# TensorE: the output projection of two slots back, moved from the slot's end to behind z's projection

## The diff under test

TensorE's `out_proj` of slot s-2, with the wait on `wo_ready` that goes with it, is issued right behind `z_proj` of slot s, ahead of the q/k products, the sums and the mix product. No instruction, operand, buffer or semaphore is added or taken away, and no other engine's program changes.

```diff
--- before.py
+++ after.py
@@ -874,6 +874,10 @@
                     if j < NV:
                         pe.wait_ge(wvz_ready, i * 4 + (2, 4)[j])
                     z_proj(s, v, c * CH)
+                    if s >= NV:
+                        if j in (2, 3):
+                            pe.wait_ge(wo_ready, i * NV + j - 1)
+                        out_proj(s - NV, v, v)
                     done = half_of(i, j, n_qk, n_before)
                     if done and done[1] == 1:
                         pe.wait_ge(ms_ready, max(s // NV - 1, 0))
@@ -888,10 +892,6 @@
                     if j == NU - NV:
                         pe.wait_ge(ld_mix_end, (i + 1) * (16 * QB * NV))
                     apply_mix(s, v, c * CH)
-                    if s >= NV:
-                        if j in (2, 3):
-                            pe.wait_ge(wo_ready, i * NV + j - 1)
-                        out_proj(s - NV, v, v)
 
                 for j in range(NU):
                     slot(j)
```

## What the kernel has to compute

```python
x = x + attn(cond(x))                       # attn: gated delta rule, 16 q/k heads, 32 v heads of 128
x = x + ffn(lora(x))                        # ffn: silu(x W1) * (x W3), Hadamard, W2
# inside attn, for each v head, tokens in sequences of 32:
v = silu(conv(x @ W_v)); z = x @ W_z        # conv: 4 taps along the tokens
o = scan of state = state*decay + k (x) ((v - k.state)*beta);  o = q.state
y = o * silu(z)
y = y * rsqrt(mean(y*y) + 1e-6) * norm_w
out += y @ W_out[head]
```

## Where the time went without the edit

| what | us |
|---|---|
| median of 3 runs | 2461.44 |
| profiled execution: its own time | 2458.59 |
| profiled execution: span of the trace | 2456.8 |
| TensorE matmul busy | 2364.1 (96%) |
| VectorE busy | 1908.6 (78%) |
| GpSimd busy | 1785.7 (73%) |
| ScalarE busy | 1414.0 (58%) |
| chain that ended last: TensorE's share | 93% |
| start of TensorE's first matmul in one odd slot without q/k half, and in the next slot | 2064.52, 2070.05 |
| VectorE's adds to `acc`, 600 to 1800 us: idle before them until `rstd` | 24.7 |

### Its profile

How to read it: one execution, slowest core, us unless ns; L and a number is a source line. 1 busy time by engine, 2 the same in 40 slices (tenths; PEclk the granted TensorE clock), 3 DMA queues, 4 the chain that set the end, 5 groups by cost and what they waited for, 6 DMA issues and landing times.

```text
span 2456.8 us, 70811 instructions
## 1 busy us (share of the span) xinstructions
PE 2364.1 (96%) x29120; PEld 2047.3 (83%) x29120; DVE 1908.6 (78%) x3293; ACT 1414.0 (58%) x2644; POOL 1785.7 (73%) x1696
## 2 busy tenths in 40 slices
PE   6758999999999999999999999999999999999999
PEld 5547888888888888888888888888888888788888
DVE  5676898888898989898989888888888888642222
ACT  5745666666666666666666666666665554423232
POOL 2587988898888888888888888797978971432322
PEclk9878999999999999999999999999999999999999
DMA  4212112112121212121212121212121111000000
GB/s 129 58 33 65 52 37 61 30 50 41 50 41 50 40 50 41 50 41 50 41 50 41 50 41 50 41 50 41 46 40 44 32 36 64 1 9 17 9 17 18
DMA packets 238865, 105.02 MB, mean 43 GB/s; under 512 B 218080, under 2 KB 227040, under 8 KB 234080
## 3 DMA queue, kind: packets, MB, share of 16 engines
q1 hardware_dynamic: 170832, 83.13, 12.6%
q10 hardware_dynamic: 67584, 17.05, 3.0%
q0 software_dynamic: 144, 0.52, 0.1%
HBM read 61.08 MB, written 39.58 MB: 41 GB/s over the span
## 4 chain that ended last, share of the span: by engine, by line
PE 93%; ACT 2%; DVE 2%; issue 2%; POOL 1%; DMA 1%; POOLq 0%; ACTq 0%; DVEq 0%
PE psA L725 15%; PE psW L851 15%; PE psB L725 15%; PE psS L725 12%; PE psO L841 10%; PE psT L821 4%; PE psW L927 4%; PE psR L832 3%; PE psR L773 3%; PE psA L927 2%; PE psB L927 2%; PE psR L927 2%; PE psS L927 2%; PE psR L779 1%; DVE conv L1351 1%
## 5 line engine op out<-in xcount | busy, mean ns | idle before, releaser
L1351 DVE SCALAR_TENSOR_TENSOR conv<-psA,taps_v,conv 128x496 f32<-128x496 f32 (+2 forms) x768 | 546.6, 712 | 11.2 <-ACT conv L1123 0.7
L1387 DVE SCALAR_TENSOR_TENSOR acc<-psW,rstd,acc 128x256 f32<-128x256 f32 x1024 | 424.1, 476 | 122.8 <-PE psW L851 74.4
L282 POOL TENSOR_TENSOR solve<-solve,step_tmp 128x62 f32<-128x62 f32 (+17 forms) x496 | 442.4, 892 | 38.9
L1351 DVE SCALAR_TENSOR_TENSOR conv_half<-psS,taps_qk,conv_half 128x496 f32<-128x496 f32 (+2 forms) x648 | 461.0, 711 | 7.7
L280 POOL TENSOR_TENSOR step_tmp<-solve 128x62 f32<-128x62 f32 (+17 forms) x496 | 411.9, 830 | 32.0
L851 PE MATMUL psW<-wo_hi,y_halves 128*128 128x256 f32 x2048 | 398.7, 293 | 3.6 <-DVE acc L1387 3.6
L620 POOL TENSOR_TENSOR rstd<-ms,half 128x8 f32<-128x8 f32 x128 | 209.5, 1636 | 225.8 <-ACT ms L1158 225.8
L851 PEld LDWEIGHTS psW<-wo_hi,y_halves 128*128 128x128 f32 x2048 | 316.0, 191 | 4.4 <-DVE acc L1387 4.1
L841 PE MATMUL psO<-mixbuf,vtok 128*128 128x128 f32 x2048 | 288.4, 284 | 31.7 <-issue 24.5
L841 PEld LDWEIGHTS psO<-mixbuf,vtok 128*128 128x128 f32 x2048 | 257.4, 193 | 51.9 <-issue 25.7
L851 PE MATMUL psW<-wo_lo,y_halves 128*128 128x256 f32 x1024 | 289.2, 282 | 0.0
(11 more groups left out here) (262 smaller groups left out, 5566.2 us busy)
## 6 DMA issues: line engine op xcount, KB each, us to landing
prods_d<-rows ACTq DMA_DIRECT2D x128, 130.0 KB, 2.9
solve<-prods_d SPq DMA_DIRECT2D x16, 1040.0 KB, 4.8
mix_d<-solve SPq DMA_DIRECT2D x16, 1024.0 KB, 3.9
mixbuf<-mix_d SPq DMA_DIRECT2D x128, 112.0 KB, 2.9
wvz_in<-in_w_vz SPq DMA_DIRECT2D x16, 516.0 KB, 4.1
wqk_in<-in_w_qk SPq DMA_DIRECT2D x16, 260.0 KB, 2.7
acc<-in_x SPq DMA_DIRECT2D x8, 512.0 KB, 6.5
wo_in<-in_w_o SPq DMA_DIRECT2D x16, 256.0 KB, 4.4
```

Of the source, the lines that this page charges most:

```text
L282: lambda: eng.tensor_tensor(rows_, rows_, tmp, ALU.subtract))
L1351: return dve.scalar_tensor_tensor(d, s, w[:, TAPS - 1 - j:TAPS - j], d, ALU.mult, ALU.add)
L1387: last = dve.scalar_tensor_tensor(acc[:, quad + q, :], psWv[:, q, :], rstd[:, u // NV % 2, par, q:q + 1], acc[:, quad + q, :], ALU.mult, A ...
```

## On the chip

Run time stayed within half a per cent, up by 0.2%.

| | median us | range | ratio to the kernel before, 95% interval |
|---|---|---|---|
| before, 13 runs | 2459.63 | 2456.05 to 2462.65 | |
| after, 13 runs | 2463.66 | 2462.97 to 2465.64 | 1.002 (1.0013 to 1.0027) |

The change made the kernel 4.0 us slower, 0.2%, clear of the measurement's uncertainty. The profiled execution took 2463.81 us with a span of 2462.0 us; TensorE was busy 2366.4 us of it (96%, as before), VectorE 1895.8, GpSimd 1786.5, ScalarE 1377.6.

The account below looks back on a forecast made before the run. TensorE was taken to bound the kernel where the change acts, so only gaps could be won or lost: 2461.4 - 8 + 6, about 2459 us, range 2447 to 2474.

Parts of the forecast that it names:

- 8 us won at the mix product: Odd slots with a q/k half: mix no longer waits for `vtok`, 0.10 us in 108 slots, up to 11 us, counted 8.
- 6 us lost elsewhere: Later gating and `rstd`: 3 us in short slots, some 2 us in slots with q/k, 1 us at the last mix.
- The loss in the short slots: 20 short slots without q/k: VectorE's add moves 0.88 us, equal to its slack; perhaps 0.1 to 0.2 us each, 3 us.
- The loss in the long slots: Slots with q/k have more slack and lose only where GpSimd is late with `rstd`: some 2 us.
- the last mix: End of the kernel: the last mix stands 0.7 us nearer the end, costing 1 us.

## Looking back

### Why the prediction was wrong

The forecast was 2459 us, 2 us faster: 8 us won at the mix product, 6 us lost elsewhere. Measured was 4.0 us slower, within the range given but on the other side. (The kernel walks 16 periods of 16 slots; slot 13.9 is slot 9 of period 13. Times of single slots are of one profiled execution of each kernel.)

**The main cause.** The change does two things at once: it puts the output projection ahead of the mix, and ahead of the sums for the norm (in slots with a q/k half also of the q/k products). The first alone makes the kernel faster, 2456.15 us against 2459.54. The second costs 7.5 us on top of it (2463.66 us). The sums of the even slots then come 1.5 us later against the slot's start, and two chains hang on them. ScalarE works its list in order: it waits for the sums to make `ms`, and in some slots an exponential with two table loads (1.28 us each) stands behind `ms`, and the next slot's y, first convolution step and `vtok` behind that. GpSimd makes `rstd` from `ms` in 1.64 us, and VectorE's add, which must be done before the convolution, waits for it: 34.3 us in 27 waits before, 45.9 us in 92 with the full change, 1.8 us in 2 with the output projection ahead of the mix alone. The Trainium skill says the same of the order in its page "PSUM — Partial Sum Buffer", section "Engine vs sequencer instructions": the lists of ScalarE, VectorE and GpSimd are strictly first in, first out. The trace agrees: with the exponential behind a late `ms` (1906.11), ScalarE took up the y activation only at 1910.59.

**The gain of 8 us: the step that failed.** The prediction took one odd slot, in which the mix waited for `vtok`, held that with the output projection in between `vtok` is always early, and counted 108 such slots at 0.10 us each, 8 us in all. The 0.10 us is right: that slot went from 7.03 to 6.92 us. But only slot 1 of a period has it to win, because ScalarE splits a weight ahead of `vtok` there; the odd slot two further on took 6.91 us before and 6.92 after. Some 13 slots at 0.11 us are 1.4 us. The rows for it were in the trace of before: the total of the waits was 4.2 us in 1200 us. Nor is `vtok` always early: in slots 1.15, 2.13 and 13.13, behind an exponential, TensorE waited for it 2.79, 1.88 and 0.96 us before and 2.79, 1.88 and 0.94 us after, because the late sums made `vtok` later by as much as the projection filled. There was the larger gain, which the prediction didn't see: with the projection ahead of the mix but not of the sums the waits are 1.30, 0.45 and 0 us, and the three slots together take 5.7 us less than before. Part of that is TensorE's clock: behind the wait in slot 1.15 the granted clock was 0.57 over 4 us before, and 1.00 with the shorter wait.

**The loss in the short slots: right in kind, too small.** The 40 slots without a q/k half (slot 13.8 on) have 5.5 to 6.4 us of work for TensorE, the others 6.9 to 8.6. The prediction worked out that in the short odd slots VectorE's add moves by 0.88 us, and that this was exactly its slack. That was right: the add moved by 0.89 us, and the regular odd slots lost 0.05 us each, less than the 0.1 to 0.2 us forecast. Missed was what comes on top: 0.6 and 1.1 us in slots 13.9 and 14.13, where GpSimd's `rstd` is late; 0.5 us in 14.3, where VectorE splits a weight ahead of the add; and 2.5 us in slots 13.13 and 13.14 behind the exponential, 1.6 of them by the lower clock. The prediction followed the sums to `rstd`; it did not follow them to ScalarE, where `ms` stands ahead of the exponential, and put nothing for that. From slot 13.8 to 15.13 the measured loss was 6.1 us, where 3 us were forecast for the short slots. The new order in the 40 short slots alone cost 3.65 us; in the other slots alone its time could not be told from the kernel before (ratio 1.0002, 0.9994 to 1.0011).

**The loss in the long slots: named, too small, and hidden by gains.** That the order in the slots with a q/k half costs nothing on balance doesn't mean that the other engines keep up there. For late `rstd` the prediction gave 2 us; slots 0.7, 2.5 and 2.7, where the add waits 1.7 to 1.8 us for `rstd`, lost 2.4 us together, and slot 7 of periods 3 to 12, where it waits 1.2 us, 0.2 us each, 4.4 us in all; slot 1 of the periods and slot 2.13 won. With the projection ahead of the mix but not of the sums slot 7 of periods 3 to 12 takes 6.93 us as before. Against the kernel with the projection ahead of the mix but not of the sums, periods 0 to 2 take 5.9 us more (408.7 against 402.8) and slots 13.8 to 15.13 6.4 us more: the cost of overtaking the sums lies in both.

**The end.** One us was given for the last mix; from slot 15.14 on the kernel took 0.7 us longer (351.6 against 350.9).

**What stays open.** Periods 0 to 2 were 2.5 us shorter in the profiled execution after the change, and slot 1.0 alone more than that: in the kernel before TensorE stood 1.69 us in the middle of the sums there, waiting for nothing the profile shows, and then ran the output projection at a lower clock (the slot took 11.90 us, and 8.57 after). Slot 1.0 was long in all three kernels that issue the projection at the end of that slot (9.61 to 11.90 us) and short in the three that issue it earlier (8.56 to 8.58), but a stop of 1.2 us came in slot 4.12 of one of the latter. One execution of each can't say whether the order decides it. Which part of the 7.5 us is the exponential's and which `rstd`'s, and which the late q/k products', was read from the slots or not at all, and not run apart.

### What to carry to other kernels

When work is moved forward on a full engine, everything it overtakes moves back, and a small thing overtaken can matter more than the work moved: here 0.64 us of sums fed three other engines. Follow each overtaken result to the end of its chain on every engine, with what stands behind it in that engine's order, before counting what the moved work wins. A wait seen in one slot is to be counted in the slots that have it: total of the waits over the stretch, not one row times the number of slots.

### What the runs showed of the hardware

- With the mix's eight 128x128 products between two groups of 32-column ones (the q/k norm products and the sums), an even slot took 8.83 us; with the mix behind both groups, 8.57 for the same instructions. In slots without the q/k products the sums behind the mix cost nothing (6.39 against 6.40 us). What in the order costs the 0.26 us was not run apart.
- After a wait of TensorE of 0.94 us for `vtok` and 0.65 us for the convolution, the matmuls of the next v projection started 0.43 us apart instead of 0.23 (1914.99, 1915.41, 1915.84), with a granted clock of 0.59 of full speed over 4 us, and of 0.50 from 1915.9 to 1918.0: the lower of its levels, 1.2 GHz. The same waits in the kernel with the new order in short slots only were not followed by it (granted clock 1.00 from 1912.5 to 1916.5; slot 13.14: 6.41 us against 7.98). The Trainium skill, page "TensorE: Matmul & The Clock Gate", section "What's actually happening", has these two levels and nothing between; the starts of the matmuls agree with it.
- ScalarE's table load took 1.28 us and its next activation began 0.01 us later (1906.30 to 1907.59). The Trainium skill, page "ScalarE: Activation LUTs", section "What ACT_TABLE_LOAD costs", gives 1283 ns for the load, as here, and 1380 ns more for a drain with every switch, which this trace doesn't show.
- TensorE stood for 1.69 us inside a run of small matmuls for nothing that the profile shows (and for 1.20 us in another kernel). The timeline of the kernel before, slot 1.0:

```profile
...
320.56 0.43 PE L832 MATMUL psR<-ones,ysq 128*32 128x1 f32 x30 [1.69 <-issue]
...
```
